# Softplus as one ScalarE function in four Mamba layers, and GpSimd scaling the probabilities in three cross attentions

### Which function is being tuned?

```python
# one Mamba layer, 4 of them; DI = 512 channels, DS = 16 states
xi = silu(conv(xi))
dt, Bm, Cm = split(xi @ x_proj)
dt = jax.nn.softplus(dt @ dt_proj + dt_b)
A = -jnp.exp(A_log)
h[t] = exp(dt[t] * A) * h[t-1] + dt[t] * Bm[t] * xi[t]
y[t] = sum_s h[t] * Cm[t] + xi * D
y = y * silu(z);  out = y @ out_proj
# cross attention of one transformer layer
h = layernorm(x)
q, k, v = heads(h @ wq), heads(ctx @ wk), heads(ctx @ wv)
probs = jax.nn.softmax(q @ k.T * scale)
x = x + merge(probs @ v) @ wo + bo
h = layernorm(x)       # then the feed forward part
```

### What was edited?

In Mamba, ScalarE writes dt + bias with Identity, and after the last of the four channel groups it loads another function table, takes Softplus in place over two halves of 1152 columns and loads the former table back. VectorE keeps one pass, the multiplication by x, in steps 30 and 31. The decays of ScalarE no longer wait for VectorE's softplus passes but for ScalarE's own. The scratch that Abs and Exp used was laid over the padded convolution input, so its zero columns are now written once, by GpSimd, and not in each window.

In the cross attention, GpSimd multiplies the probabilities by the inverse sum in place of VectorE. The variance product, the deviation and the norm of a layer norm come one step later, with the pipeline one step longer; the norms of the last layer norm of a layer begin one step later. The second half of an output projection comes two steps after the first, not one, and for the last sequence it is written into PSUM bank 0 instead of bank 1.

```diff
--- before.py
+++ after.py
...
@@ -76,7 +73,7 @@
 END_AT = {6: ("O", 0), 8: ("O", 1)}
 SILU_X, SILU_Z = 21, 1
 
-SOFTPLUS = {27: (0, False), 28: (0, True), 30: (KD, False), 31: (KD, True)}
+DTX_AT = {30: 0, 31: KD}
 NBB = 4
 
 FIRST = [("ms", 0, 0), ("xz", 0, 1), ("xz", 1, 2), ("xz", 2, 0), ("xz", 3, 1), ("cv", 0, 2), ("cv", 1, 0), ("cv", 2, 1),
...
@@ -484,7 +476,7 @@
                     npar = nxt % 2
                     off = npar * (KI * T)
                     hb = (nxt % NB) * T
-                    k0 = 10
+                    k0 = 6
                     step = [0]
 
                     def own(ins, wait=True):
@@ -537,16 +529,16 @@
                             act.sem_inc(s_free, 1)
                         if kind == "dt":
                             bias = WA[:, A_DTB + i:A_DTB + i + 1]
-                            act.activation(half(DT[:, bass.ds(off + i * T, T)]), pair(), ACT.Relu, bias=bias)
-                            own(act.activation(E[:, i, :].rearrange("p (a n) -> p a n", a=2), pair(), ACT.Abs, bias=bias))
+                            own(act.activation(half(DT[:, bass.ds(off + i * T, T)]), pair(), ACT.Identity, bias=bias))
                             act.sem_inc(s_free, 1)
-                            if i % 2:
-                                two = slice(i - 1, i + 1)
-                                own(act.activation(E[:, two, :], E[:, two, :], ACT.Exp, scale=-1.0))
-                                act.activation(LG[:, two, :], E[:, two, :], ACT.Ln, bias=SHRC[:, 0:1], scale=SHRINK)
-                                sq = DTX[:, bass.ds(off + (i - 1) * T, KD * T)].rearrange("p (c t) -> p c t", c=KD)
-                                own(act.activation(sq, E[:, two, :], ACT.Relu, bias=EDGC[:, 0:1], scale=-1.0))
-                                act.activation(sq, sq, ACT.Square, bias=EDGC[:, 1:2], scale=-HALF_ROOT).then_inc(s_sp, 1)
+                            if i == (KI - 1 if scan else KD - 1):
+                                act.preload_act_table_set("softplus")
+                            if i == KI - 1 or not scan and i % KD == KD - 1:
+                                for h in range(2) if scan else (i // KD,):
+                                    dt = DT[:, bass.ds(off + h * HC, HC)]
+                                    act.activation(dt, dt, ACT.Softplus).then_inc(s_sp, 1)
+                            if i == KI - 1:
+                                act.preload_act_table_set("natural_log_exp_and_others")
                             if i == (KI - 1 if scan else 0):
                                 own(act.activation(ALOG[:, :], WA[:, A_LOG:A_COLS], ACT.Exp))
                                 act.activation(NEGA[:, bass.ds(npar * (KI * DS), KI * DS)], ALOG[:, :], ACT.Copy,
@@ -575,7 +567,7 @@
                     def decay(j):
                         h, s = j // DS, j % DS
                         if j == DS:
-                            act.wait_ge(s_dt2, START + n + 1)
+                            act.wait_ge(s_sp, START + 2 * n + 2)
                         if j >= NDA or end:
                             act.wait_ge(s_scan, START + n * NJ + j - NDA + 1)
                         for c in range(HK):
@@ -586,7 +578,7 @@
                         ins.then_inc(s_da, 1)
 
                     if scan:
-                        act.wait_ge(s_dt, START + n + 1)
+                        act.wait_ge(s_sp, START + 2 * n + 1)
                         act.wait_ge(s_nega, START + n + 1)
                         decay(0)
                         decay(1)
...
@@ -629,9 +621,7 @@
             @block.gpsimd
             def _(pool):
                 pool.memset(EPSC[:, :], EPS).then_inc(s_zero, 1)
-                pool.memset(SHRC[:, :], SHRINK).then_inc(s_zero, 1)
-                pool.memset(EDGC[:, 0:1], EDGE).then_inc(s_zero, 1)
-                pool.memset(EDGC[:, 1:2], EDGE * HALF_ROOT).then_inc(s_zero, 1)
+                pool.memset(XPAD[:, :, 0:PAD], 0.0).then_inc(s_pad, 1)
                 pool.memset(DA[:, :, :], 0.0).then_inc(s_zero, 1)
 
                 def body(n, scan, prep, end):
...
@@ -681,25 +664,11 @@
                                                            in1=RSTD[:, :], op0=ALU.mult, op1=ALU.mult)
                         ins.then_inc(s_hn, 1)
 
-                    def pad():
-                        dve.memset(XPAD[:, :, 0:PAD], 0.0).then_inc(s_pad, 1)
-
-                    def softplus(of, k, part_two):
-                        if not part_two:
-                            dve.wait_ge(s_sp, START + of * (KI // KD) + k // KD + 1)
+                    def times_x(of, k):
+                        dve.wait_ge(s_sp, START + of * (KI // KD) + k // KD + 1)
                         o = of % 2 * (KI * T) + k * T
-                        dt = DT[:, bass.ds(o, KD * T)].rearrange("p (c t) -> p c t", c=KD)
-
-                        e, ln = E[:, k:k + KD, :], LG[:, k:k + KD, :]
-                        if not part_two:
-                            own(dve.scalar_tensor_tensor(out=dt, in0=ln, scalar=0.0, in1=dt, op0=ALU.max, op1=ALU.add))
-                            own(dve.scalar_tensor_tensor(out=dt, in0=e, scalar=EDGE, in1=dt, op0=ALU.min, op1=ALU.add))
-                        else:
-                            own(dve.tensor_tensor(DT[:, bass.ds(o, KD * T)], DT[:, bass.ds(o, KD * T)],
-                                                  DTX[:, bass.ds(o, KD * T)], ALU.subtract))
-                            own(dve.tensor_tensor(DTX[:, bass.ds(o, KD * T)], DT[:, bass.ds(o, KD * T)],
-                                                  XS[:, bass.ds(o, KD * T)], ALU.mult))
-                            dve.sem_inc(s_dt2 if k else s_dt, 1)
+                        dve.tensor_tensor(DTX[:, bass.ds(o, KD * T)], DT[:, bass.ds(o, KD * T)], XS[:, bass.ds(o, KD * T)],
+                                          ALU.mult).then_inc(s_dt2 if k else s_dt, 1)
 
                     def drive(j):
                         dve.wait_ge(s_bc[j % NBB], 16 * (n * (NJ // NBB) + j // NBB + 1))
...
@@ -740,19 +707,18 @@
                         if scan:
                             drive(j)
                             recur(j)
-                        if n == 0 and j in (1, 2):
-                            softplus(0, KD, j == 2)
+                        if n == 0 and j == 2:
+                            times_x(0, KD)
                         if end and j == 2:
                             gate(n - 1, 1, off)
                         if scan and j == 17:
                             gate(n, 0, eoff)
                         if prep and j == 3:
                             norm()
-                            pad()
                         if scan and not prep and j - 1 in LAST_AT:
                             final_scale(LAST_AT[j - 1][1])
-                        if prep and j in SOFTPLUS:
-                            softplus(nxt, *SOFTPLUS[j])
+                        if prep and j in DTX_AT:
+                            times_x(nxt, DTX_AT[j])
                 windows(body)
                 final_scale(NB - 1)
 
@@ -814,7 +780,7 @@
 def cross_norms(l):
 
     at = {2: job(l, 1, NB - 1)}
-    at.update({NP * (b + 1) + 7: job(l, 2, b) for b in range(NB - 1)})
+    at.update({NP * (b + 2): job(l, 2, b) for b in range(NB - 1)})
     return at
 
 
@@ -1121,6 +1087,12 @@
                     pool.wait_ge(s_sq, START + g + 1)
                     pool.tensor_tensor(LSQ[:, g % 2, 0, :], LSQ[:, g % 2, 0, :], LSQ[:, g % 2, 1, :], ALU.add).then_inc(s_sqs, 1)
 
+                def scale_probs(l, it):
+                    e = l * NITS + it
+                    pool.wait_ge(s_cr, START + e + 1)
+                    p, r = PB[:, it % 2, :].rearrange("p (i d) -> p i d", i=8), CST[:, it % 2, 2, :]
+                    pool.tensor_tensor(p, p, r.unsqueeze(2).broadcast_to([P, 8, SC]), ALU.mult).then_inc(s_cp, 1)
+
                 pool.memset(VP[:, 0:4096], 0.0).then_inc(s_vz, 1)
                 zero_blocks()
                 for l in range(NT):
@@ -1130,9 +1102,13 @@
                         for j in range(2):
                             pool.tensor_scalar(PR[:, n % 3, j, :], PR[:, n % 3, j, :], INV[:, n % 4, j:j + 1], None,
                                                ALU.mult).then_inc(s_ps, 1)
-                    for at in sorted(CN_AT[l]):
-                        halves_added(CN_AT[l][at])
-                        squares_added(CN_AT[l][at])
+                    for at in range(NITS + 5):
+                        if at in CN_AT[l]:
+                            halves_added(CN_AT[l][at])
+                        if 0 <= at - 2 < NITS:
+                            scale_probs(l, at - 2)
+                        if at - 1 in CN_AT[l]:
+                            squares_added(CN_AT[l][at - 1])
                     if l == 0:
                         pool.wait_ge(s_ca, START + TBASE[1])
                         zero_blocks()
@@ -1324,32 +1300,35 @@
 
                     def finish(b, m):
```

(66 more changed lines are left out.)

### What did one profiled run look like?

The page is one execution under the profiler, slowest core; times in us unless marked ns, Lnnn a source line. Parts: engine busy times, 40 slices in busy tenths (PEclk is TensorE's granted clock), DMA queues, the critical chain, the costliest instruction groups (busy, mean ns, idle before and its releaser), DMA issues.

```text
span 5323.6 us, 53508 instructions
## 1 busy us (share of the span) xinstructions
PE 4809.0 (90%) x18808; PEld 2634.2 (49%) x18808; DVE 3922.3 (74%) x3821; ACT 2369.1 (45%) x4094; POOL 2613.6 (49%) x1337
## 2 busy tenths in 40 slices
PE   7888898888888889867999789999999999999999
PEld 4455555555555455533555444555544445554444
DVE  4999999999999999985877634666655256665641
ACT  5555655555556555533444333333332233333321
POOL 2555555555555555655888114666600056665000
PEclk8899999999999999988999999999999999999999
DMA  2343444444444443440000010000001000001000
GB/s 106 140 146 137 146 148 146 144 144 146 147 139 143 145 149 133 149 139 24 1 1 13 16 40 1 1 1 1 25 24 40 0 1 1 1 1 48 1 0 16
DMA packets 112901, 372.93 MB, mean 70 GB/s; under 512 B 30080, under 2 KB 34944, under 8 KB 109696
## 3 DMA queue, kind: packets, MB, share of 16 engines
q1 hardware_dynamic: 112640, 369.52, 19.9%
HBM read 366.20 MB, written 3.28 MB: 69 GB/s over the span
## 4 chain that ended last, share of the span: by engine, by line
PE 45%; DVE 6%; ACT 2%; issue 1%; POOL 1%; DVEq 0%; ACTq 0%; POOLq 0%
PE PS L1186 6%; PE PS L1196 6%; PE PS L1211 6%; PE PS L1165 5%; PE PS L1372 5%; PE PS L1383 3%; PE PS L1174 3%; PE PS L1222 2%; PE PS L1332 2%; PE PS L1296 1%; DVE PA L1729 1%; DVE CST L1727 1%; PE PS L1305 1%; PE PS L1152 1%; PE PS L1284 1%
## 5 line engine op out<-in xcount | busy, mean ns | idle before, releaser
L645 POOL TENSOR_TENSOR UH<-UH,BC 128x1152 f32<-128x1152 f32 x512 | 1345.2, 2627 | 1068.3 <-DVE U L714 1068.3
L1131 POOL TENSOR_SCALAR PA<-PA,INV 128x512 f32<-128x512 f32 x768 | 1190.6, 1569 | 548.9 <-DVE INV L1645 548.9
L392 PE MATMUL Y<-UH,ident_sb 128*128 128x512 f32 (+1 forms) x3072 | 1177.1, 528 | 242.7 <-POOL UH L645 135.7
L722 DVE TENSOR_TENSOR_SCAN UH<-DA,U 128x1152 f32<-128x1152 f32 x512 | 1307.1, 2553 | 21.8 <-ACT DA L583 4.4
L392 PEld LDWEIGHTS Y<-UH,ident_sb 128*128 128x128 f32 x3072 | 590.3, 203 | 869.4 <-issue 575.4
L1457 ACT ACTIVATE PA<-PS,NMX 128x512 f32<-128x512 f32 x768 | 519.4, 684 | 718.7 <-DVE NMX L1639 564.4
L583 ACT ACTIVATE DA<-DT,NEGA 128x575 f32<-128x575 f32 x1024 | 718.6, 763 | 107.4 <-DVE UH L722 76.1
L714 DVE TENSOR_TENSOR U<-DTX,BC 128x1152 f32<-128x1152 f32 x512 | 699.2, 1366 | 63.0 <-DMA BC<-bc_rows 10.3
L1654 DVE COPY VP<-PS 128x512 f32<-128x512 f32 x768 | 494.6, 685 | 254.2 <-PE PS L1196 233.1
L1639 DVE TENSOR_REDUCE NMX<-PS 128x2 f32<-128x1024 f32 x384 | 452.3, 1218 | 59.1 <-PE PS L1186 59.1
L1196 PEld LDWEIGHTS PS<-ident_sb,PA 128*128 128x128 f32 x3072 | 350.8, 142 | 241.0 <-issue 195.4
(11 more groups left out here) (162 smaller groups left out, 5309.4 us busy)
## 6 DMA issues: line engine op xcount, KB each, us to landing
BC<-bc_rows SPq DMA_DIRECT2D x512, 576.0 KB, 3.7
ARENA<-mamba_a SPq DMA_DIRECT2D x16, 1421.0 KB, 7.3
ARENA<-pair_w SPq DMA_DIRECT2D x4, 3072.0 KB, 10.6
WB<-mamba_b SPq DMA_DIRECT2D x16, 514.0 KB, 5.0
VP<-ff_w SPq DMA_DIRECT2D x2, 3072.0 KB
WO<-out_w SPq DMA_DIRECT2D x4, 1024.0 KB
stream<-x_t SPq DMA_DIRECT2D x2, 1024.0 KB, 10.1
ARENA<-pair_w SPq DMA_DIRECT2D x4, 512.0 KB, 5.0
```

The lines of the kernel that those rows point to most:

```text
L392: mm = pe.matmul(Y[:, a:b], IDENT[:, :], UH[:, SLOT[j], a:b], start=(s == 0), stop=(s == DS - 1), skip_group_check=True)
L645: pool.tensor_tensor(h, h, BC[:, j % NBB, 1, :].unsqueeze(1).broadcast_to([P, HK, T]), ALU.mult).then_inc(s_hc, 1)
L722: dve.tensor_tensor_scan(UH[:, SLOT[j], :], DA[:, j % NDA, :], U[:, 0:HC], 0.0, ALU.mult, ALU.add).then_inc(s_scan, 1)
L1131: pool.tensor_scalar(PR[:, n % 3, j, :], PR[:, n % 3, j, :], INV[:, n % 4, j:j + 1], None, ALU.mult).then_inc(s_ps, 1)
```

### What were the times without the change?

| | before |
|---|---|
| time, median of 3 | 5324.02 us (5321.16 to 5324.08) |
| profiled execution, its own time | 5326.33 us |
| its span in the trace | 5323.6 us |
| PE (TensorE) busy | 4809.0 us, 90% |
| DVE (VectorE) busy | 3922.3 us, 74% |
| ACT (ScalarE) busy | 2369.1 us, 45% |
| POOL (GpSimd) busy | 2613.6 us, 49% |
| mean granted TensorE clock | 0.956 |

### What was expected?

The prediction took VectorE to bound Mamba, with TensorE the nearer limit after it, and TensorE as the busier engine in the cross attentions. It summed 5324 - 130 - 25 = 5169, about 5168 us, between 5138 and 5205 us.

### What happened to the run time?

New time over old: 0.9608, so faster.

The changed kernel takes 5114.38 us (median of 4, 5111.73 to 5117.63) against 5324.01 us: a ratio of 0.9608, 95% interval 0.9591 to 0.9624, or 210 us less. The span of the profiled execution is 5112.1 us.

The account below looks back on a forecast made before the run.

Parts of the forecast that it names:

- VectorE bounds Mamba, and its removed passes count nearly in full: Mamba: VectorE, busy 9.62 of 10 us at a window's end, loses three passes per softplus, 137.9 us, nearly all counted.
- The burst on ScalarE hides: Mamba, step 27: two table loads and two Softplus passes, together 5.1 us, hide because decays stand two steps ahead.
- 13 us given back by late sums of TensorE: Mamba's windows: TensorE, idle 3 of the last 10 us, has little room in shorter windows; late sums cost 13 us.
- 5 us from the shorter ScalarE chain at the start: Mamba's start: of VectorE's single 44.5 us wait, a small part, 5 us, goes with the shorter ScalarE chain.
- 130 us for Mamba in all: Mamba: gain of about 130 us from removed VectorE passes and a shorter start wait, less time lost to late sums.
- 25 us in the cross attentions, as TensorE hardly waits for the product: Cross attentions: 25 us from TensorE's gaps, mostly 21.0 us waiting for the previous half's addition; product leaving VectorE hardly counts.

### Why was the prediction wrong in size?

The main cause of the measured outcome: in Mamba, VectorE is the engine that sets the time, and the single Softplus takes 93 of its passes out of the windows and three out of the start. With passes of that size put back as spare work, 131 us came back, while 75 us of spare ScalarE work added 5 us. That is 131 of the 210 us gained. The cross attentions gave another 60 us, and the last 19 or so come with Mamba's part: 10 at the start and 8 in its windows.

The forecast was 5168 us, 130 us from Mamba and 25 us from the cross attentions, with 5138 us as the lower bound. It failed above all in the cross attentions, where it put the product that leaves VectorE at next to nothing; moved alone, the product brought 35 us.

**VectorE bounds Mamba, and its removed passes count nearly in full: right.** They were busy for 137.9 us, and spare passes of the same size, 137.5 us, brought 131 back; the three at the start fell into a wait there.

**The burst on ScalarE hides: right.** The two table loads are 1283 ns each in the changed kernel, the two Softplus passes 1156 ns each, and even with two more passes of 1164 ns for each half all of Mamba's windows together grew by 2 us. The Trainium skill, on the page "ScalarE: Activation LUTs", section "What ACT_TABLE_LOAD costs", puts the load at about 1283 ns, and this trace agrees. The same section of the Trainium skill adds a drain of about 1380 ns for each switch; here ScalarE was idle for 1.6 us in all before 16 loads of the Softplus table and for 0.3 us before its 32 passes, so that the measurement shows no such drain in these places.

**13 us given back by late sums of TensorE: wrong, there was no give-back.** The prediction took TensorE's 3 us of idle time at a window's end as all its room. But a part of that idle time was itself made by what the change removed. TensorE waited for ScalarE to read each dt product twice, once by Relu and once by Abs, before it could use the PSUM pair again. TensorE's waits from 100 to 2260 us, in the kernel before:

```profile
PE PAIR L348 <- ACTq L542: 55.0, 15, 3.7
PE PAIR L348 <- ACTq L526: 14.2, 15, 1.2
```

In the changed kernel, where one Identity pass reads it:

```profile
PE PAIR L340 <- ACTq L518: 32.5, 15, 2.2
```

The wait behind the dt products (the first row, 55.0 us) is gone, and the wait for another read of the pair (14.2 us) grew to 32.5: 69.2 us of such waits became 32.5. VectorE's wait for the sums before its gate product was 16.1 us before and 14.4 us after. So TensorE held VectorE back no more than before, in windows some 9 us shorter; how much of that is due to the shorter reads was not tried by itself.

**5 us from the shorter ScalarE chain at the start: right.** VectorE's wait there fell by 4.7 us, from 44.5 to 39.8. The first drive began 9.7 us earlier, as three VectorE passes of the first half stood on the path too; these the prediction had counted among the 137.9 us.

**130 us for Mamba in all: too small by 20.** With Mamba's part alone the kernel took 5174.5 us, 150 us less. Of the 20 us, 13 are the give-back that did not come. From the first drive to the last scan the changed kernel gained 138.7 us, and the kernel with spare passes gave back 130.8 us of them: 8 us of the gain in the windows are not the passes. The kernel before has rows of that size. The drive behind the multiplication by x waited for that pass to report its end, 31 times and 7.1 us in all, where the changed code goes on without waiting, and 16 clearings of the padding took 1.1 us of VectorE. These are a row of its waits view, 100 to 2415 us, and one of its lines view:

```profile
DVE U L714 <- DVE DTX L700: 7.1, 31, 0.2
...
L685 DVE MEMSET ARENA<- 128x12 f32 x16 | 1.1, 68 | 0.0
```

The prediction had no term for these, and they were not put back by themselves. And 4.3 us of the 150 lie outside Mamba, in the first cross attention, which ran faster with its own code unchanged.

**25 us in the cross attentions, as TensorE hardly waits for the product: wrong, this is the step that failed most.** It gave 60 us. The halves had been read rightly: with only the halves put back together 23 us returned, near the 21.0 us that the wait for the addition showed. The product had been read wrongly. With only the product back on VectorE 30 us returned, and with only the product moved 35 us were gained. The prediction looked at who waits for the product (10.5 us in all) and not at who waits for what stands behind it in VectorE's queue. That direct wait did not even shrink: TensorE's turn waits 18.2 us for GpSimd's product in the changed kernel. What shrank when only the product was moved are the waits for the passes behind it: in the second layer the wait for the query's copy, from 6.9 to 1.8 us, and in the first layer the wait for the addition to the stream, from 10.8 to 3.9 us. The windows view of the second layer's cross attention, with Mamba's part alone changed, then with the product moved as well (length, busy us of TensorE, its weight loads, VectorE, ScalarE, GpSimd, the granted clock, the DMA share, GB/s):

```profile
3748.70:3931.50 182.80, 168.60 (x656) 92.75 (x656) 125.68 (x206) 62.57 (x99) 8.36 (x6) 1.00 0.03 9
...
3732.40:3906.30 173.90, 166.56 (x655) 93.26 (x656) 104.62 (x175) 61.36 (x98) 38.63 (x36) 1.00 0.02 7
```

The stretch is 8.9 us shorter, of which 6.9 us are idle time of TensorE (182.8 - 168.6 = 14.2, 173.9 - 166.6 = 7.3) and 2.0 us busy time. In the second layer's timeline of the kernel before (start us, duration us), the product stands between the reciprocal and the copy of the query, and TensorE's next query projection waits for that copy:

```profile
3926.26 0.20 DVE L1738 RECIPROCAL CST<-CST 128x8 f32<-128x8 f32 x1
3926.50 0.69 DVE L1740 TENSOR_TENSOR PA<-PA,CST 128x512 f32<-128x512 f32 x1
...
3926.78 1.02 PE L1322 MATMUL PS<-PA,VB 128*128 128x512 f32 x2
...
3927.11 0.80 DVE L1716 TENSOR_SCALAR PA<-PS,VEC 128x512 f32<-128x512 f32 x1
...
3928.05 1.96 PE L1296 MATMUL PS<-HN,ARENA 128*128 128x512 f32 x4 [0.25 <-DVE PA L1716]
...
3932.45 1.96 PE L1296 MATMUL PS<-HN,ARENA 128*128 128x512 f32 x4 [0.25 <-DVE PA L1716]
```

In the changed kernel the copy follows the reciprocal, GpSimd's product runs beside it, and TensorE goes from the value product to the query projection with no wait:

```profile
3757.28 0.20 DVE L1717 RECIPROCAL CST<-CST 128x8 f32<-128x8 f32 x1
3757.40 0.77 DVE L1695 TENSOR_SCALAR PA<-PS,VEC 128x512 f32<-128x512 f32 x1
3757.56 1.04 POOL L1094 TENSOR_TENSOR PA<-PA,CST 128x512 f32<-128x512 f32 x1 [2.59 <-DVE CST L1717]
...
3758.67 1.88 PE L1272 MATMUL PS<-HN,ARENA 128*128 128x512 f32 x4
...
3761.72 1.02 PE L1298 MATMUL PS<-PA,VB 128*128 128x512 f32 x2
...
3762.58 1.88 PE L1272 MATMUL PS<-HN,ARENA 128*128 128x512 f32 x4
```

From one query projection to the next it is 4.40 us before (3932.45 - 3928.05) and 3.91 us after (3762.58 - 3758.67). Of these 0.49 us, 0.25 are idle time that the trace puts down to the copy. Another 0.16 lie at the value product in front: without a gap the next matmuls start 0.86 us after its start (3762.58 - 3761.72), while it is shown busy for 1.02. The last 0.08 are the projection's own row, 1.88 us for 1.96. So a gap costs more than its idle time here, at a granted clock of 1.00. Over the whole stretch of the second layer, from 182.8 us before to 165.9 after, idle time is still the larger part, 13.1 of the 16.9 us. In the first layer busy time weighs more. The windows view of that cross attention (columns as above), before:

```profile
2969.00:3108.00 139.00, 109.48 (x494) 67.86 (x492) 108.01 (x183) 46.72 (x77) 8.33 (x6) 0.91 0.08 31
```

and after:

```profile
2826.00:2940.00 114.00, 99.23 (x494) 63.93 (x493) 86.79 (x152) 47.29 (x77) 38.12 (x36) 0.97 0.10 38
```

For the same 494 matmuls TensorE is busy 10.3 us less, and its idle time falls from 29.5 to 14.8 us (139 - 109.48, 114 - 99.23): together the 25 us that the stretch is shorter. The granted clock rose from 0.91 to 0.97 of the full 2.4 GHz, and the rows that waited most before shortened most. In this stretch before, the lines view has:

```profile
L1332 PE MATMUL PS<-ATT,WO 128*128 128x512 f32 x24 | 15.0, 757 | 10.7 <-DVE stream L1746 10.7
...
L1152 PE MATMUL PS<-LSQ,ONES 128*128 128x512 f32 x6 | 5.2, 961 | 8.7 <-POOL LSQ L1122 8.7
```

and after:

```profile
L1311 PE MATMUL PS<-ATT,WO 128*128 128x512 f32 x24 | 11.3, 592 | 0.0
...
L1128 PE MATMUL PS<-LSQ,ONES 128*128 128x512 f32 x6 | 3.5, 658 | 0.0
```

Not all of the first layer's gain can be laid on the product or on the halves: with Mamba's part alone, that layer took 134.9 us where it took 139.2 in the kernel before, with the same transformer layers and a granted clock of 0.94 for 0.91. What moves the clock there was not tried.

**What stays open.** The later variance and norms were not tried alone; the two kernels that differ by them are 2 us apart, which their scatter does not separate. Their traces differ by 3.3 and 3.6 us in favour of the later norms in the second and third layer, and by 2.6 us against them in the first. The greater distance of the halves and the other PSUM bank for the last one were not tried apart. Between Mamba's last scan and the first cross attention the changed kernel loses 5.7 us; TensorE's busy time rises there from 502.8 to 508.3 us, at a granted clock of 0.93 for 0.94, and why was not tried.

### What carries over to other kernels?

When a pass is to leave an engine's queue, ask what stands behind it in that queue and who waits for that, not only who waits for the pass's own output: here the direct wait was 10.5 us, and the pass was worth 30 to 35. A gap of TensorE cost more than its idle time here, so count busy time as well when a gap is to go: in the second layer's cross attention 3.8 us of busy time went with 13.1 us of idle time at an unchanged granted clock, in the first 10.3 us with 14.8 us, as the granted clock rose. And before giving back a part of a gain to the next engine in line, look at whether its waits are made by the very work that is removed.

### What did the runs show of the hardware?

Softplus as one function takes 1156 ns for 1152 columns, as an Exp in the old chain did (1165 ns), and spare Identity passes took 1164 ns: among these three the function makes a difference of 9 ns at most.

GpSimd's product of 512 columns with the broadcast inverse takes 1043 ns where VectorE took 711, and less than its plain sum of two tiles (1268 ns). VectorE's subtraction, which reads PSUM and runs partly over it in the first layer, took 691 ns on the mean before and after. The Trainium skill, on the page "SBUF — State Buffer", section "SBUF: two separate sides", says that GpSimd and VectorE exclude each other on a shared pair of ports when VectorE reads two inputs from SBUF and GpSimd reads SBUF too. The trace agrees: in the kernel before, GpSimd's addition of squares started 0.30 us behind the start of VectorE's product, which reads the probabilities and the inverse sums from SBUF, and took 1.52 us:

```profile
3911.57 0.69 DVE L1740 TENSOR_TENSOR PA<-PA,CST 128x512 f32<-128x512 f32 x1
...
3911.87 1.52 POOL L1122 TENSOR_TENSOR LSQ<-LSQ 128x512 f32<-128x512 f32 x1 [15.96 <-ACT LSQ L1412]
```

In the changed kernel, where VectorE no longer does this product, the same addition takes 1.27 us on the mean. And the VectorE copy and the maximum that run at the same time as GpSimd's product read PSUM, and took 0.77 and 0.68 us beside it, for 0.80 and 0.68 us without it.

The pass that multiplies dt by x took 1358 ns behind another VectorE pass, in the kernel before and in the one with spare passes (1358 ns too), and 1475 ns in the changed kernel, where it follows the scan directly: 3.7 us over the 32 passes. There it also starts while GpSimd's product is in its last 0.25 us, and both read SBUF; whether the scan or GpSimd makes the difference was not tried.
